# State-space scan and routed experts on one core: fewer g rows by DMA, expert layers loaded apart, squares on another engine

## The diff under test

- g comes by DMA for one tile in four (it was two in four), and by TensorE and ScalarE for two tiles in four (it was one in four); VectorE's tile in four stays. The copied g goes to four places instead of two.
- The two halves of a copied g tile, which had steps of their own (8 and 6 steps ahead of the scan), are spread and copied in one odd step, with the first half of that step's y matmuls between the two spreads on TensorE.
- An expert's first and second layer are loaded by two DMAs with semaphores of their own, where one DMA brought both; the second layer is loaded a pair later. Weights, inputs and outputs of pairs use two buffers instead of three.
- There are 14 pairs of expert tiles in a block instead of 15, 84 instead of 90 in all.
- The square of the experts' relu is a product on GpSimd instead of an activation on ScalarE.

```diff
@@ -39,15 +39,15 @@
 NPRE = PRE * SL
 LATE = (BLK - 1) * SL + 7
 COMB = 9
-MPI = 15
-MBUF = 3
+MPI = 14
+MBUF = 2
 NPAIR = MPI * (BLK - 1 - PRE)
 NMT = 2 * NPAIR
 NXT = NMT + 4
 DLEAD, GLEAD, ULEAD = 2, 4, 3
 SUB = 4
 NPK = 4
-NGS = 4
+NGS = 2
 GSLEAD = 8
 YPART = {1: (0, 6), 3: (6, 11), 5: (11, 16)}
 assert LATE == (BLK - 1) * SL + GSLEAD - 1 and NMT >= (T * TOPK + EXPERTS * (P - 1)) // P
@@ -125,7 +125,9 @@
         XN2 = H[:, 8:12, :].rearrange("p a (b c) -> p (a b) c", c=D)
         prt3 = GS[:, :, :].rearrange("p a t -> p (a t)").bitcast(bf16).rearrange("p (a t) -> p a t", a=4)
 
-        gslot = [X[:, 4 * n:4 * n + 4, :].rearrange("p a d -> p (a d)") for n in range(NGS)]
+        xrows = [X[:, 4 * n:4 * n + 4, :].rearrange("p a d -> p (a d)") for n in range(4)]
+        gslot = xrows[0:NGS]
+        aslot = [GS[:, 0, :], GS[:, 1, :], xrows[2], xrows[3]]
 
         wup = WE[:, 0, :, :]
         wdn = WE[:, 1, :, :].rearrange("p u (k m) -> p (u k) m", k=2)
...
@@ -269,26 +272,26 @@
         def by_dma(it, c):
 
             if isinstance(it, int):
-                return sum(not vector_tile(i) and i % 2 == 0 for i in range(it * SL + c))
-            return (it - PRE) * (SL // 2) + (c + 1) // 2
+                return sum(not vector_tile(i) and i % 4 == 0 for i in range(it * SL + c))
+            return (it - PRE) * (SL // 4) + (c + 3) // 4
 
         def by_act(it, c):
 
             if isinstance(it, int):
-                return sum(not vector_tile(i) and i % 4 == 1 for i in range(it * SL + c))
-            return (it - PRE) * (SL // 4) + (c + 2) // 4
+                return sum(not vector_tile(i) and i % 4 in (1, 2) for i in range(it * SL + c))
+            return (it - PRE) * (SL // 2) + c // 4 * 2 + max(c % 4 - 1, 0)
 
         def dma_slot(c):
-            return c // 2 % NGS
+            return c // 4 % NGS
 
         def act_slot(c):
-            return c // 4 % 2
+            return c // 4 * 2 % 4 + c % 4 - 1
 
         def g_rows_dma(it, c):
-            return on_gpsimd(it, c) and c % 2 == 0
+            return on_gpsimd(it, c) and c % 4 == 0
 
         def g_copy_act(it, c):
-            return on_gpsimd(it, c) and c % 4 == 1
+            return on_gpsimd(it, c) and c % 4 in (1, 2)
 
@@ -301,15 +304,15 @@
         def a_tile(c):
             return ps[:, 2 * (c % 2):2 * (c % 2) + 2, :].rearrange("p a c -> p (a c)")
 
-        def copy_step(i, k):
-
-            return {(NPRE + 1, 0): 28, (NPRE + 1, 1): 29, (NPRE + 5, 0): 30}.get((i, k), i - 8 + 2 * k)
+        def copy_step(i):
+
+            return {NPRE + 1: 28, NPRE + 2: 29, NPRE + 5: 30}.get(i, i - 8 if i % 4 == 1 else i - 7)
 
         def copies(it, s):
 
             n = it * SL + s if isinstance(it, int) else 3 * SL + s
-            return [(k, i - n + s) for i in range(n, n + 10) for k in range(2)
-                    if NPRE <= i < LATE and i % 4 == 1 and copy_step(i, k) == n]
+            return [i - n + s for i in range(n, n + 10)
+                    if NPRE <= i < LATE and i % 4 in (1, 2) and copy_step(i) == n]
 
         def beyond(it, c):
             return isinstance(it, int) and it * SL + c >= BLK * SL
@@ -424,12 +427,21 @@
                              xg_d[bass.ds(m * 2 * P, 2 * P), :].rearrange("(u p) d -> p u d", p=P))\
                     .then_inc(s_mx[par], 16)
 
-            def load_weights(m, par):
-                es = [sp.value_load(emap[0:1, bass.ds(m * 2 + u, 1)], min_val=0, max_val=EXPERTS - 1)
-                      for u in range(2)]
+            def experts_of(m):
+                return [sp.value_load(emap[0:1, bass.ds(m * 2 + u, 1)], min_val=0, max_val=EXPERTS - 1)
+                        for u in range(2)]
+
+            def load_first(es, par):
                 for u in range(2):
-                    sp.dma_start(WE[:, par, u, :],
-                                 w_exp[bass.ds(es[u], 1)].rearrange("e p n -> (e p) n")).then_inc(s_we[par], 16)
+                    sp.dma_start(WE[:, par, u, 0:2 * INTER],
+                                 w_exp[bass.ds(es[u], 1), :, 0:2 * INTER].rearrange("e p n -> (e p) n"))\
+                        .then_inc(s_w1[par], 16)
+
+            def load_second(es, par):
+                for u in range(2):
+                    sp.dma_start(WE[:, par, u, 2 * INTER:],
+                                 w_exp[bass.ds(es[u], 1), :, 2 * INTER:].rearrange("e p n -> (e p) n"))\
+                        .then_inc(s_w2[par], 16)
 
             def store_group(F, blk, s):
 
@@ -470,22 +482,26 @@
                         i = s // 2
                         m = (it - PRE) * MPI + i
                         if i < MPI:
+                            es = experts_of(m) if i == 0 else ahead
+                            ahead = experts_of(m + 1)
                             sp.wait_ge(moe_L2, m + (i == 0))
-                            load_weights(m + 1, (i + 1) % MBUF)
+                            load_second(es, i % MBUF)
                             if i:
-                                sp.wait_ge(moe_T, m)
-                            load_inputs(m + 2, (i + 2) % MBUF)
-                        for j in ((i - 2,) if i < MPI else (i - 2, i - 1)):
-                            if j >= 0:
-                                sp.wait_ge(moe_out, m - i + j + 3)
-                                sp.dma_start(yg_d[bass.ds((m - i + j) * 2 * P, 2 * P), :].rearrange("(u p) d -> p u d", p=P),
-                                             YO[:, j % MBUF, :, :]).then_inc(s_mo[j % MBUF], 16)
+                                sp.wait_ge(moe_L1, m)
+                            load_first(ahead, (i + 1) % MBUF)
+                            sp.wait_ge(moe_T, m + 1)
+                            load_inputs(m + 2, i % MBUF)
+                        j = i - 2
+                        if j >= 0:
+                            sp.wait_ge(moe_out, m - i + j + 3)
+                            sp.dma_start(yg_d[bass.ds((m - i + j) * 2 * P, 2 * P), :].rearrange("(u p) d -> p u d", p=P),
+                                         YO[:, j % MBUF, :, :]).then_inc(s_mo[j % MBUF], 16)
...
@@ -576,6 +594,12 @@
                         b = c // PAIRS % NBATCH
                         nc.gpsimd.tensor_tensor(U[:, c % 4, :], rows, B2[:, b * L:(b + 1) * L],
                                                 ALU.mult).then_inc(u_pool, 1)
+                    i = s // 2
+                    m = (it - PRE) * MPI + i
+                    if moe and s % 2 == 0 and 1 <= i <= MPI:
+                        pool.wait_ge(moe_relu, m)
+                        pool.wait_ge(moe_L2, m)
+                        nc.gpsimd.tensor_tensor(AS[:, :, :], RL[:, :, :], RL[:, :, :], ALU.mult).then_inc(moe_sq, 1)
...
@@ -690,21 +714,20 @@
                         outputs(it, m - 2, i - 2)
                     if moe and s % 2 == 0 and 1 <= i <= MPI:
                         act.wait_ge(moe_L1, m)
+                        act.wait_ge(moe_sq, m)
                         nc.scalar.activation(RL[:, :, :], ps[:, 4, 0:2 * P].rearrange("p (u t) -> p u t", u=2), ACT.Relu)\
                             .then_inc(moe_relu, 1)
-                        act.wait_ge(moe_relu, m)
-                        act.wait_ge(moe_L2, m)
-                        nc.scalar.activation(AS[:, :, :], RL[:, :, :], ACT.Square).then_inc(moe_sq, 1)
                     if moe and s % 2 == 0 and i < MPI:
                         act.wait_ge(moe_T, m + 1)
                         nc.scalar.copy(XT[:, :, :, :].rearrange("p u k t -> p (u k t)"), ps[:, 6, :]).then_inc(moe_xT, 1)
-                    for k, c in copies(it, s):
-                        act.wait_ge(ga_bcast, 2 * by_act(it, c) + k + 1)
-                        if k == 0 and not (isinstance(it, int) and it * SL + c - 8 < NPRE):
-                            act.wait_ge(u_pool, by_gpsimd(it, c - 8) + 3)
-                        nc.scalar.copy(GS[:, act_slot(c), 512 * k:512 * k + 512], ps[:, 5, :]).then_inc(g_copied, 1)
-                    if moe and s == SL - 1:
-                        outputs(it, m - 1, MPI - 1)
+                    for c in copies(it, s):
+                        for k in range(2):
+                            act.wait_ge(ga_bcast, 2 * by_act(it, c) + k + 1)
+                            if k == 0 and isinstance(it, int) and it * SL + c - 8 < NPRE:
+                                act.wait_ge(xs_stored, 16)
+                            elif k == 0:
+                                act.wait_ge(u_pool, by_gpsimd(it, c - 8) + 3)
+                            nc.scalar.copy(aslot[act_slot(c)][:, 512 * k:512 * k + 512], ps[:, 5, :]).then_inc(g_copied, 1)
...
@@ -1156,8 +1179,8 @@
                                 pe.wait_ge(moe_relu, NPAIR)
                             bcast_g(it, c, k)
                     if s % 2 == 1:
-                        for k, c in copies(it, s):
-                            bcast_ga(it, c, k)
+                        for c in copies(it, s):
+                            bcast_ga(it, c, 0)
```

(56 more changed lines are left out.)

## The computation

```python
xn = (x - mu) / sqrt(var + 1e-5) * norm_w + norm_b
proj = xn @ x_proj_w.T
delta, B_ssm, C_ssm = split(proj, [128, 192], axis=-1)
delta = softplus(delta @ dt_proj_w.T + dt_proj_b)
A = -exp(A_log)
C_used = C_ssm[:, arange(L) % 64, :]
def step(h, inp):                       # over 1024 tokens; h is (2, 256, 64)
    dt, b, xt, c = inp
    h = exp(dt[:, :, None] * A) * h + dt[:, :, None] * b[:, None, :] * xt[:, :, None]
    return h, einsum('bdn,bn->bd', h, c)
y = scan(step, ...)
attn = (y + xn * D_param) @ out_proj_w.T

route_w = top-6 of 64 experts, out of 4 of 8 groups, normalised, times 2.5
shared = relu2(x2d @ w_up_shared) @ w_down_shared
h = einsum('th,ehi->tei', x2d, w1_experts)     # 256 -> 128 per expert
a = relu2(h) * route_w[:, :, None]             # relu2(v) = relu(v) ** 2
routed = einsum('tei,eih->th', a, w2_experts)  # 128 -> 256
out = x + attn + shared + routed
```

## The kernel as it stood

| | before |
|---|---|
| median of 3 runs | 1207.87 us (1202.8 to 1208.18) |
| the profiled execution's own time | 1214.77 us |
| its span in the profile | 1212.6 us |
| busy, whole span: TensorE, VectorE, ScalarE, GpSimd | 64%, 77%, 47%, 47% |
| busy in 500 to 600 us: TensorE, VectorE, ScalarE, GpSimd | 83.09, 79.58, 67.84, 54.31 us |
| granted TensorE clock, DMA share, rate in 500 to 600 us | 0.91, 0.89, 245 GB/s |
| bytes moved by DMA | 232.26 MB |

### Profiler output for the unedited kernel

One profiled execution on the slowest core, in us unless ns is written; L12 is line 12 of the kernel. 1 busy time (PEld: TensorE's weight loads), 2 busy tenths in 40 slices (PEclk: granted clock), 3 DMA queues, 4 the chain that ended last, 5 costly groups with the idle time before them and its releaser, 6 DMA issues. The chain is left out here.

```text
span 1212.6 us, 21512 instructions
## 1 busy us (share of the span) xinstructions
PE 774.9 (64%) x6823; PEld 482.1 (40%) x6824; DVE 930.9 (77%) x842; ACT 566.0 (47%) x847; POOL 575.3 (47%) x391
## 2 busy tenths in 40 slices
PE   1686940112557886989779888789788884332435
PEld 1634530001224554555456455456455551111124
DVE  6579958825999876978788788879768786777873
ACT  0222255312236765767667677667657662111100
POOL 4002177772006554555455555555555554655620
PEclk9688985555567998989889899979989886656567
DMA  9990046831035988999898888989889893322223
GB/s 335 340 317 1 1 151 206 280 108 48 12 78 161 260 236 232 242 262 265 202 271 256 235 244 267 268 221 255 256 230 263 252 280 104 91 81 80 87 79 104
DMA packets 190418, 232.26 MB, mean 192 GB/s; under 512 B 51170, under 2 KB 146787, under 8 KB 190051
## 3 DMA queue, kind: packets, MB, share of 16 engines
q1 hardware_dynamic: 181090, 205.61, 58.9%
q0 software_dynamic: 9216, 25.18, 6.5%
HBM read 153.52 MB, written 77.07 MB: 190 GB/s over the span
## 5 line engine op out<-in xcount | busy, mean ns | idle before, releaser
L949 DVE TENSOR_TENSOR_SCAN H<-ps,U 128x1024 f32<-128x1024 f32 x256 | 582.2, 2284 | 75.4 <-ACT ps L674 72.4
L674 ACT ACTIVATE ps<-ps,Acur 128x1024 f32<-128x1024 f32 x256 | 279.1, 1091 | 314.1 <-PE ps L1113 226.7
L577 POOL TENSOR_TENSOR U<-X,B 128x1024 f32<-128x1024 f32 x100 | 236.9, 2369 | 351.7 <-DMA X<-g_d 214.9
L1113 PE MATMUL ps<-PK,sel 24*128 24x512 bf16 x824 | 159.3, 459 | 275.3 <-DVE H L949 107.6
L1102 PE MATMUL ps<-H,CB 128*32 128x128 f32 x4096 | 249.3, 396 | 15.6 <-issue 9.6
L1113 PEld LDWEIGHTS ps<-PK,sel 24*128 24x128 bf16 x824 | 41.8, 94 | 385.2 <-issue 337.3
L1102 PEld LDWEIGHTS ps<-H,CB 128*32 128x32 f32 x4096 | 149.1, 132 | 99.3 <-issue 42.8
L1171 PE MATMUL ps<-XT,WE 128*128 128x128 f32 x720 | 107.7, 296 | 43.3 <-DMA WE<-w_exp_dram 43.2
L608 POOL DMA_INDIRECT WE<-yg_d,slot x96 | 93.7, 976 | 72.9 <-DVE XN L972 45.3
L928 DVE TENSOR_TENSOR U<-ps,B 128x1024 f32<-128x1024 f32 x57 | 69.0, 1210 | 72.9 <-remote 44.1
L577 POOL TENSOR_TENSOR U<-GS,B 128x1024 f32<-128x1024 f32 x50 | 118.9, 2377 | 10.7 <-DVE H L949 7.1
(11 more groups left out here) (146 smaller groups left out, 650.4 us busy)
## 6 DMA issues: line engine op xcount, KB each, us to landing
X<-g_d SPq DMA_DIRECT2D x200, 256.0 KB, 5.0
WE<-w_exp_dram SPq DMA_DIRECT2D x182, 256.0 KB, 3.7
xg_d<-CB SPq DMA_DIRECT2D x23, 1024.0 KB, 11.3
XG<-xg_d SPq DMA_DIRECT2D x92, 256.0 KB, 4.7
yg_d<-YO SPq DMA_DIRECT2D x90, 256.0 KB, 4.8
PK<-pk_d SPq DMA_DIRECT2D x64, 128.0 KB
pk_d<-GS SPq DMA_DIRECT2D x16, 256.0 KB
X<-x_dram SPq DMA_DIRECT2D x4, 512.0 KB, 5.6
```

What stands on the lines that cost most here:

```text
L577: nc.gpsimd.tensor_tensor(U[:, c % 4, :], rows, B2[:, b * L:(b + 1) * L], ALU.mult).then_inc(u_pool, 1)
L674: nc.scalar.activation(a_tile(c), a_tile(c), ACT.Exp, scale=Acur[:, b, pair:pair + 1]).then_inc(a_ready, 1)
L949: V.tensor_tensor_scan(H[:, (s // GRP % 2) * GRP + s % GRP, :], a_tile(s), U[:, s % 4, :], 0.0, ALU.mult, ALU.add).then_inc(scan_done, 1)
L1113: return mm(ps[:, bank, :], sel[32 * g:32 * g + ROWS, c % SUB, :], PK[32 * g:32 * g + ROWS, c // SUB % NPK, :], start=True, stop=True)
```

## Timing with the edit

New time over old: 1.0395, so slower.

The changed kernel took 1254.48 us (median of 10 runs, 1250.13 to 1262.68) against 1206.52 us for the kernel before on the same chip: a ratio of 1.0395, 95% interval 1.0361 to 1.043. 48 us were lost; 12 us were forecast (1220 us, against the 1207.87 us known then).

What follows compares the result with a forecast made beforehand. In the looped blocks' 192 steps, VectorE's scans and TensorE are close to full, and TensorE's in-order waits set the step; 86 us added and 74 us removed from 1207.87 us gave 1220 us, range 1186 to 1250.

Steps and rivals of the forecast that it cites:

- handoff: Looped blocks, odd steps: TensorE's second broadcast waits for ScalarE's copy of the first g half; 86 us added.
- 74 us of relief: TensorE in the looped blocks: most of 57 us of DMA waits gone, and 17 us from six fewer expert pairs.
- Its chain: Odd steps: ScalarE copies the first half only after XT copy and decay, stalling TensorE; 108 us with extra broadcasts.
- absorption: A fifth of the 108 us falls where TensorE would have waited for a scan anyway, leaving 86 us.
- An added spread: TensorE in the looped blocks: each extra broadcast of g costs 0.1 us.
- GpSimd's square: Expert relu's square: taking it from ScalarE saves little; GpSimd has room, as products are made three steps ahead.
- The strongest way to the other side: Looped blocks: half the handoff absorbed, 54 us against 74, ending near 1188 us; chance of over 0.5% faster 0.27.

## Looking back

### Why the prediction was right in direction and wrong in size

The forecast was 1220 us, 12 us slower: 86 us added by a handoff between TensorE and ScalarE, 74 us of relief. Measured were 1254.48 us, 48 us slower and just beyond the range of 1186 to 1250.

**The main cause: both halves of a copied g tile pass through one PSUM bank within one odd step.** It was named, and it is shown: with each half in a step of its own, that step's y in one piece again, and the same loads, squares and spreads, the kernel took 1216.47 us instead of 1254.48 (ratio to the kernel before 1.0113 instead of 1.0395), so 34 (by the ratios) to 38 of the 48 us are this arrangement's. Brought alone into the kernel before, which has half as many copied tiles, it cost 20 us (1.0168).

**Its chain was right; the slower TensorE behind it was not foreseen.** The forecast counted waits and took TensorE's durations as fixed: about 0.5, 0.9, 0.9 and 1.8 us of waiting in eight steps, 108 us in all with the spreads, 86 after absorption. The waits measured 0.4 us on average for one half of the tiles and 1.15 for the other, 1.8 at most, 63.8 us in all, and they took the place of 57 us of waits for DMA. So against the kernel before TensorE's idle time in the loop even fell, from 101 to 89 us. What grew was its busy time, by 47 us, at a granted clock of 0.87 instead of 0.92: behind a wait of 1.47 us the second layer took 2.08 us, elsewhere 1.13. With the halves in steps of their own the waits were almost as long in total (57.8 us) but nearly all between 0.6 and 0.9 us, the clock was 0.92 again, and TensorE's busy time in the loop was 36 us less. An added spread was put at 0.1 us; the spreads' busy time rose from 159.3 to 213.7 us for 100 more of them, 0.5 us each.

The Trainium skill (TensorE: Matmul & The Clock Gate, What's actually happening) says that a gate sets TensorE's clock to one of two levels by how busy the engine has lately been. The trace agrees with two levels: the same matmuls took 1.13 and 2.08 us at granted clocks of 1.00 and 0.50. That the long waits alone pull it down is not shown: with the longest filled by transposes that nobody reads, the kernel still took 1250.89 us at a clock of 0.89, and other second layers ran slow.

**The 86 us did come out where SyncE was relieved, in part by luck.** With SyncE, the engine that issues the DMAs, freed of reading the expert numbers (the weights come from fixed places, and tokens meet the wrong experts), the changed kernel took 1249.84 us and the one with the halves apart (the second between the expert layers) 1161.16 us: 89 us. Of their loops, 62 us are TensorE's idle time and 28 us its busy time. But the forecast made up its 86 us of waits and, for some 10 us, of added spreads; that a third of the 89 us is slower work was not in it, so the agreement is in part luck. Where SyncE still reads the numbers, it holds the kernel up as soon as the handoff is gone, and the same parting of the halves gives back 29 us (ratios 1.0395 and 1.0152).

**The step that failed: 74 us of relief from fewer bytes and fewer pairs.** TensorE's 57 us of waits for weights and inputs were put down to the bytes moved. They vanished, as forecast, but they also shrink to 0.6 us at unchanged traffic when only the handoff is added, and the waits for weights fell from 39 to 15 us and those for inputs from 17 to 1 us, with the kernel 3% faster, when in the kernel before nothing changed but that SyncE read no expert numbers. They came from a full SyncE: 1.5 us a pair without an issue, and issues for 125 us in 200. Halving g's transfers and splitting each weight load in two exchanges one kind of issue for another (in 200 us: 62 g transfers and 58 weight loads before, 30 and 108 with the halves between the layers), and with the handoff gone the kernel still stood 1.1 to 1.5% above the kernel before. Relieved of the reading, it ran 1161.16 us, and the kernel before 1161.73: no net gain from 34 MB less and six pairs fewer, the added copies included. Instead of 74 us less, all that is left of the change without the handoff came to 14 to 18 us more with the numbers read, and to nothing without.

That the longer list of issues makes this remainder fits the rows, but weight loads put together again with all else as changed weren't tried.

So two terms were wrong in size and of opposite sign: where the numbers are read, taking the handoff away gave back less than half of its 86 us, and the relief didn't come. That the forecast missed by only 34 us is owed to this offset: 86 us and no relief would have given 1294 us, 36 us and the full relief 1170. That it had the direction right is owed to the handoff.

**GpSimd's square: right.** With the square back on ScalarE the kernel took 1258.24 us, ratio 1.0439 against 1.0395, intervals overlapping.

**The strongest way to the other side** (half of the handoff absorbed, 1188 us) didn't come: with the handoff almost fully away the kernel still ended at 1211 to 1216 us.

### What to carry to other kernels

A wait for a DMA says that data came late, not that the transfer was slow: before you cut bytes, look at when the transfer was issued, and whether the issuing engine ever waits. An engine that reads registers and issues without a single wait is a bottleneck that no list of waits shows. Limits don't add up: the same handoff, taken away, gave back 29 us while a full SyncE stood behind it and 89 us without. And price a stall on TensorE also by the busy time of the work behind it: with one PSUM bank turned around twice within a step the loop's clock was 0.87, with the halves in steps of their own 0.92.

### What the runs showed of the hardware that was not expected

- Reading two expert numbers into SyncE's registers cost 1.5 to 1.9 us for each pair; without it the kernel before was 3.0% faster (ratio 0.9696; 1161.73 against 1200.29 us).
- Nearly the same waiting on TensorE went with 36 us more or less of busy time in the loop: 63.8 us, 22 of 82 waits above 1.2 us, at a clock of 0.87; 57.8 us, nearly all waits between 0.6 and 0.9 us, at 0.92. The longest waits alone don't explain it: with them filled the clock was 0.89.
- With reading removed, the kernel before ran its 16 DMA engines at a share of 1.00 and 269 GB/s through the loop; the 0.89 that had looked like their limit was not.
